# A four-layer graph network in one kernel: raw rows gathered first, a last layer of plain rows, operands in PSUM, carries kept on the chip

## The chip, the cores and the metric

One Trainium2 chip, one core. The metric is the device time of one execution, in microseconds. The kernel before was timed three times: median 5809.53 us, from 5791.1 to 5841.11 us.

## The reference

A graph has 6250 nodes with 64 values each and 106,250 edges (source, destination), of which 6250 are self loops; the edges come sorted by destination. Four layers run one after the other. After each one the result is added to the nodes' values, and each node is normalised over its 64 values.

```
layer 0:  m[e] = x[src[e]] @ W[type16[e]]              out[n] = sum of m[e] over edges into n
layer 1:  att[e] = beta * cos(x[dst[e]], x[src[e]])    out[n] = sum of softmax(att)[e] * x[src[e]]
layer 2:  e = leaky_relu(x[src]@Wl + x[dst]@Wr) . att  (6 heads), softmax over the edges into n,
          out[n] = selu(mean over heads of the sum of p[e,h] * (x[src]@Wl)[h] + bias)
layer 3:  agg[n, b] = sum of coeff[type8[e], b] * x[src[e]]   (b = 0, 1)
          out[n] = agg[n] (128 values) @ W(128 x 64) + bias + x @ loop_weight
x = layernorm(x + layer(x)), four times
```

## The kernel before

**Layout.** The edges are padded to 128 x 832: partition p holds 832 edges that follow each other in order of destination. A layer goes over them in 52 chunks of 16 columns (128 x 16 edges). The nodes lie as 128 x 49, done in 7 groups of 7 columns.

**A gather** is one indirect DMA that POOL (GpSimd) issues, in a helper at L178: it brings the rows of one column of edges, one row per partition. So each layer issues 832 of them, one after another, and POOL takes them in program order. A gather waits until the chunk's buffer is free; what frees it differs by layer.

**Sums by destination.** VectorE runs a segmented running sum along the columns: `row[j] = flag[j] * row[j-1] + row[j]`, one instruction per column (L454 in layers 0 and 3, L696 in layer 1, L1152 in layer 2), so 16 dependent steps per chunk. SyncE stores each chunk to a DRAM table (s0 to s3). A node's sum stands in the row of its last edge.

**The seam between partitions.** A node's edges may begin in one partition and end in the next. After the last chunk a "mend" puts that right: once all stores have landed, a gather of 128 rows (by the indices `fixg`) out of the table, a matmul and an addition (L477, L482), a scatter back (by `fixs`, helper L182). Then come the node gathers: 49 indirect DMAs by `endi` that fetch each node's row, and the node step (in layers 0 and 3 an addition and the normalisation, L492 to L500).

**Layer 0** first builds a table y0 of x @ W for all 16 relations (6250 x 16 rows of 64 values, 25.6 MB): TensorE transposes X (L516) and multiplies (L544), VectorE and ScalarE copy half of it each out of PSUM (L553), SyncE stores it in 24 pieces. When all have landed, the gathers of the messages begin (table row 16*src + type), into a ring of four chunk buffers. VectorE has beside the running sums a histogram of the destinations: per chunk two wide comparisons (L344, L346) and 16 small matmuls on TensorE (L352), and hashes that look whether the edge list holds each edge in both directions (L1652 to L1662). A histogram chunk is compared into the same buffers as the chunk before, so VectorE waits at L344 for TensorE's 16 matmuls.

**Layer 1** gathers rows of 65 values. Per chunk VectorE fills the destination rows (L631, 16 steps), multiplies, reduces and takes the running maximum (L650 to L670, 8 steps), weighs the rows (L684) and sums (L696). ScalarE takes the exponential (L675).

**Layer 2** is the one with dense work: TensorE transposes (L981), multiplies by Wl and Wr (L996), takes the attention products (L1012, L1027). ScalarE takes the relu out of four PSUM banks in turn (L1003) and two thirds of the weighted rows (L1138, 32 instructions a chunk); VectorE the rest (L1122, four a chunk of 1024 values) and the sums (L1152).

**Node step of layer 2** (after the mend): per group VectorE runs weights and weighted sums (L1257 to L1273, three operations of 2688 values among them), TensorE projects (L1290, L1298), VectorE finishes with selu and normalisation (L1318 to L1338); then TensorE and ScalarE build a table y3 = x @ W3 for the 8 relations of layer 3 (L1380, L1391), 12.8 MB, and VectorE adds the loop term (L1404, L1406).

**Layer 3** waits for the table y3, then gathers its rows (table row 8*src + type) and runs the running sums of 64 values (L454), as layer 0 without the histogram. Mend, node gathers and the last normalisation follow.

Of the kernel before, what the change touches and what calls it, by code (L numbers as in the profile page):

```python
# [16 lines left out]
R3 = 8  # L17
H = 6
# [9 lines left out]
NGR = CH // 4  # L28
LAM, ALP = 1.0507009873554805, 1.6732632423543772
# [42 lines left out]
def build(nc, x, src, dst, et16, et8, w0, beta, wl, wr, att, bias2, w3, coeff, hbias, loopw, out):  # L72
# [11 lines left out]
    y3 = dram("y3", (NN * R3, D))  # L84
# [3 lines left out]
    s3 = dram("s3", (EP + 1, D))  # L88
# [6 lines left out]
    with ExitStack() as ctx:  # L95
        names = ["ab", "ae", "am", "ap", "ar", "at", "ax", "bad", "bb", "edges", "f1", "f2", "fin", "fina", "flag", "fr",
# [7 lines left out]
        names += ["lin0", "lin3"]  # L104
        names += [f"g_{i}" for i in range(NX)] + [f"s_{i}" for i in range(4)] + [f"x_{i}" for i in range(3)]
# [19 lines left out]
        lower = sb("lower", [P, P])  # L125
        sm = sb("sm", [P, 32])
# [12 lines left out]
        W3 = sb("W3", [P, R3 * D + D])  # L139
# [8 lines left out]
        wb = sb("wb", [P, 2, D])  # L148
# [38 lines left out]

        def rows_view(tab, sl):
            return tab.rearrange("(p l) d -> p l d", l=NL)[:, sl, :].rearrange("p l d -> p (l d)")
# [6 lines left out]
        pidx = sm[:, 30:31].bitcast(I32)  # L196
        zt = arena(31500, CH * D)
# [8 lines left out]
        hsb = arena(19000, 64)  # L206
        xdv = xd.rearrange("(p j) d -> p j d", j=NC)
# [4 lines left out]
        sq = arena(19300, GN, D)  # L212
        mu = arena(19800, GN)
# [125 lines left out]
        def hist_v(e, c, k, ch):  # L339
            if ch == 0:  # L340
                c.hold()
            else:
                e.wait_ge(S[f"hpe{min(k, 1)}"], k // 2 * NCH + ch)
            v.tensor_tensor(ohh, bc(dhi[:, ch * CH:(ch + 1) * CH].unsqueeze(2), [P, CH, 98]),  # L344
                            bc(hi98.unsqueeze(1), [P, CH, 98]), ALU.is_equal).then_inc(S[f"hoh{min(k, 1)}"], 1)
            v.tensor_tensor(ohl, bc(dlo[:, ch * CH:(ch + 1) * CH].unsqueeze(2), [P, CH, 64]),  # L346
                            bc(lo64.unsqueeze(1), [P, CH, 64]), ALU.is_equal).then_inc(S[f"hoh{min(k, 1)}"], 1)

        def hist_t(e, k, ch):
# [4 lines left out]
            m.then_inc(S[f"hpe{min(k, 1)}"], 1)  # L354

# [74 lines left out]
        fr0 = arena(19100, D)  # L430
# [4 lines left out]
        def linear_chunk_g(e, L, tab, idx, c):  # L435
            b = c % NBUF
            buf = GB[:, b, :].rearrange("p (j d) -> p j d", j=CH)
            if c >= NBUF:
                e.wait_ge(S[f"s_{b}"], stored_before(L, b) + 16 * (c // NBUF))
                e.wait_ge(S[f"lin{L}"], lin_at(c - NBUF + 1, 0))  # L440
            for j in range(CH):
                gather(buf[:, j, :], tab, idx[:, c * CH + j:c * CH + j + 1], f"g_{b}")

        def linear_chunk_v(e, L, c):
            b = c % NBUF
            buf = GB[:, b, :].rearrange("p (j d) -> p j d", j=CH)
            prev = GB[:, (c - 1) % NBUF, :].rearrange("p (j d) -> p j d", j=CH)
            e.wait_ge(S[f"g_{b}"], gathered_before(L, b) + 16 * CH * (c // NBUF + 1))
            for j in range(CH):
                if c == 0 and j == 0:  # L450
                    continue
                if c or j > 1:
                    e.wait_ge(S[f"lin{L}"], lin_at(c, j) - 1)
                v.scalar_tensor_tensor(out=buf[:, j, :], in0=buf[:, j - 1, :] if j else prev[:, CH - 1, :],  # L454
                                       scalar=gf[:, c * CH + j:c * CH + j + 1], in1=buf[:, j, :],
                                       op0=ALU.mult, op1=ALU.add).then_inc(S[f"lin{L}"], 1)

        def linear_chunk_y(e, L, st, c):
            b = c % NBUF
            e.wait_ge(S[f"lin{L}"], lin_at(c, CH - 1))  # L460
            load(e, chunk_view(st, c), GB[:, b, :], f"s_{b}")

        Tl0 = GB[:, (NCH - 1) % NBUF, (CH - 1) * D:CH * D]

        def stored_all(e, L, n):
            for b in range(n):
                e.wait_ge(S[f"s_{b}"], stored_before(L, b) + 16 * len(range(b, NCH, n)))
# [7 lines left out]
        def mend_linear_t(e, L):  # L475
            e.wait_ge(S[f"lin{L}"], NC - 1)
            t.matmul(PS[2][:, 0:D], Cq[:], Tl0, start=True, stop=True).then_inc(S["pmd"], 1)  # L477

        def mend_linear_v(e, L):
            e.wait_ge(S["rowg"], 16 * (L + 1))  # L480
            e.wait_ge(S["pmd"], 1 + L // 3)
            v.tensor_tensor(fr0, fr0, PS[2][:, 0:D], ALU.add).then_inc(S["fr"], 1)  # L482
# [118 lines left out]
        def q1_at(c):  # L601

            return 8 * c - 1 if c else 0
# [641 lines left out]
        def weighted_v(e, q):  # L1245
# [9 lines left out]
            if q:  # L1255
                e.wait_ge(S["u"], q)
# [625 lines left out]
```

## Time and profile before

| What | Value |
|---|---|
| median of the three runs | 5809.53 us |
| profiled execution | 5813.4 us, its span 5811.6 us |
| mean granted TensorE clock | 0.617 |
| POOL busy | 3773.6 us (65%), 3641 instructions |
| VectorE (DVE) busy | 2595.6 us (45%), 6949 instructions |
| TensorE (PE) busy, weight loads (PEld) | 1449.7 us (25%), 640.6 us (11%) |
| ScalarE (ACT) busy | 1066.2 us (18%) |
| DMA moved | 511.78 MB, 88 GB/s over the span |

The table is part one of the profile's page. Busy time of POOL is the time in which it runs an instruction, here nearly always an indirect DMA's descriptors; the pause between two of them, in which the next is issued, is not busy. "Idle before" is the time an engine stood still just ahead of an instruction, with what ended it.

### The profile page before, as it was taken

What the parts mean: (1) busy time and instruction counts of PE and PEld (TensorE: products, weight loads), DVE (VectorE), ACT (ScalarE), POOL (GpSimd) and SP (SyncE); (2) the same over time, 40 slices, a digit from 0 to 9 for tenths busy, and PEclk for the clock granted to TensorE, in tenths of its full rate; (3) what the DMA queues carried; (4) which work ended last, traced back from release to release, by engine and by line L of the source; (5) the groups of instructions that cost most, each with busy time, mean ns of one, the idle gap of its engine ahead of it and who ended that gap; (6) DMA issues with size and microseconds to landing.
All of it is one profiled execution on the core that took longest, in us unless ns stands there. A gap on an engine that the chain in (4) does not pass through costs nothing.

```text
span 5811.6 us, 29259 instructions
## 1 busy us (share of the span) xinstructions
PE 1449.7 (25%) x5965; PEld 640.6 (11%) x5965; DVE 2595.6 (45%) x6949; ACT 1066.2 (18%) x3112; POOL 3773.6 (65%) x3641
## 2 busy tenths in 40 slices
PE   6000000000000000000447777778775300000000
PEld 3000000000000000000112222223224200000000
DVE  4243433334264455445226766767687322222222
ACT  2000000000000000000236666667673200000000
POOL 1766766666667676774556666667635477777775
PEclk8555555555555555555668888989887755555555
DMA  5222222221232222222114444445444221111111
GB/s 217 69 72 55 78 74 67 66 72 37 46 81 61 65 68 78 64 68 58 42 47 154 168 157 150 175 152 177 150 175 132 77 51 45 49 45 49 45 49 40
DMA packets 186876, 511.78 MB, mean 88 GB/s; under 512 B 69783, under 2 KB 72986, under 8 KB 176824
## 3 DMA queue, kind: packets, MB, share of 16 engines
q1 hardware_dynamic: 68824, 381.39, 17.5%
q0 software_dynamic: 117856, 128.36, 11.1%
q14 instruction: 144, 1.18, 0.1%
q8 instruction: 52, 0.85, 0.1%
HBM read 183.80 MB, written 325.51 MB: 88 GB/s over the span
## 4 chain that ended last, share of the span: by engine, by line
DVE 27%; PE 14%; another core or an unknown queue 13%; issue 11%; ACT 6%; POOL 4%; DMA 1%; POOLq 0%; DVEq 0%; ACTq 0%
DVE AR L454 11%; PE ps L996 7%; DVE AR L631 5%; POOL AR L178 3%; PE ps L1012 3%; DVE AR L696 3%; ACT AR L1138 2%; ACT AR L1003 2%; DVE AR L650 1%; DVE AR L652 1%; DVE AR L684 1%; PE ps L981 1%; PE ps L1027 1%; ACT AR L988 0%
## 5 line engine op out<-in xcount | busy, mean ns | idle before, releaser
L178 POOL DMA_INDIRECT AR<-xt,Si x1664 | 1743.4, 1048 | 871.6 <-issue 509.1
L178 POOL DMA_INDIRECT AR<-y,R x832 | 839.4, 1009 | 459.0 <-issue 249.9
L178 POOL DMA_INDIRECT AR<-y,I x832 | 861.2, 1035 | 354.7 <-issue 275.2
L454 DVE SCALAR_TENSOR_TENSOR AR<-AR,gf 128x64 f32<-128x64 f32 x1662 | 474.1, 285 | 1131.9 <-DVE AR L454 508.3
L996 PE MATMUL ps<-AR,WLR 128*128 128x512 f32 x1248 | 687.0, 671 | 221.4 <-issue 121.6
L1152 DVE SCALAR_TENSOR_TENSOR AR<-AR,gf 128x390 f32<-128x390 f32 x780 | 485.2, 622 | 351.9 <-ACT AR L1138 262.1
L1138 ACT ACTIVATE AR<-AR 128x64 f32<-128x64 f32 x1664 | 496.2, 347 | 0.0
L1003 ACT ACTIVATE AR<-ps 128x512 f32<-128x512 f32 x624 | 371.2, 595 | 312.8 <-remote 140.1
L631 DVE SCALAR_TENSOR_TENSOR AR<-AR,gf 128x64 f32<-128x64 f32 x831 | 234.4, 282 | 304.2 <-remote 155.6
L352 PE MATMUL ps<-AR 128*98 128x64 bf16 x832 | 80.1, 270 | 1116.9 <-DVE AR L346 971.8
L797 PE MATMUL ps<-AR,ones 128*128 128x384 f32 (+1 forms) x6 | 3.7, 758 | 1412.3 <-DVE AR L758 1412.3
L344 DVE TENSOR_TENSOR AR<-AR,hi 128x1568 bf16<-128x1568 int32 x52 | 93.5, 1799 | 548.9 <-remote 493.3
L477 PE MATMUL ps<-AR,Cq 128*128 128x64 f32 x4 | 1.4, 442 | 1165.4 <-DVE AR L454 1165.4
L996 PEld LDWEIGHTS ps<-AR,WLR 128*128 128x128 f32 x1248 | 228.5, 209 | 527.4 <-issue 361.6
L178 POOL DMA_INDIRECT AR<-s,endi x196 | 217.5, 1110 | 103.2 <-issue 56.7
L696 DVE SCALAR_TENSOR_TENSOR AR<-AR,gf 128x65 f32<-128x65 f32 x780 | 219.7, 282 | 103.2 <-remote 75.8
L1012 PE MATMUL ps<-AR,A 128*32 128x512 f32 x1248 | 236.5, 668 | 37.9 <-ACT AR L1003 37.4
L1122 DVE TENSOR_TENSOR AR<-AR 128x1024 f32<-128x1024 f32 x208 | 240.3, 1216 | 6.3 <-ACT AR L1104 6.3
L1594 ACT ACTIVATE AR<-AR 128x7 f32<-128x7 f32 x7 | 1.5, 208 | 1305.3 <-DVE AR L497 1267.7
L675 ACT ACTIVATE AR<-AR 128x17 f32<-128x17 f32 (+1 forms) x52 | 11.3, 218 | 1250.1 <-DVE AR L664 527.2
L969 DVE SCALAR_TENSOR_TENSOR AR<-AR,gf 128x64 f32<-128x64 f32 x831 | 229.9, 277 | 7.3 <-DMA AR<-xt,Dd 4.9
L1638 ACT ACTIVATE AR<-AR 128x7 f32<-128x7 f32 x7 | 1.5, 209 | 1245.3 <-DVE AR L497 1235.8
(268 smaller groups left out, 2327.2 us busy)
## 6 DMA issues: line engine op xcount, KB each, us to landing
s<-AR SPq DMA_DIRECT2D x52, 3168.0 KB
s<-AR SPq DMA_DIRECT2D x104, 512.0 KB
AR<-xd SPq DMA_DIRECT2D x104, 512.0 KB
s<-AR SPq DMA_DIRECT2D x52, 528.0 KB
xd<-AR SPq DMA_DIRECT2D x52, 512.0 KB
AR<-xt,Si POOLq DMA_INDIRECT x1664
y<-AR SPq DMA_DIRECT2D x24, 1024.0 KB, 3.9
AR<-y,R POOLq DMA_INDIRECT x832
```

The costliest lines, as they stand in the source:

```text
L178: g.indirect_dma_start(out=o, out_offset=None, in_=table, in_offset=bass.IndirectOffsetOnAxis(ap=idx, axis=0)).then_inc(S[sem], 16)
L344: v.tensor_tensor(ohh, bc(dhi[:, ch * CH:(ch + 1) * CH].unsqueeze(2), [P, CH, 98]), bc(hi98.unsqueeze(1), [P, CH, 98]), ALU.is_equal).then ...
L454: v.scalar_tensor_tensor(out=buf[:, j, :], in0=buf[:, j - 1, :] if j else prev[:, CH - 1, :], scalar=gf[:, c * CH + j:c * CH + j + 1], in1 ...
L631: v.scalar_tensor_tensor(out=XFv[:, j, :], in0=XFv[:, j - 1, :] if j else XFp[:, CH - 1, :], scalar=gf[:, c * CH + j:c * CH + j + 1], in1= ...
L696: v.scalar_tensor_tensor(out=Sv[:, j, 0:65], in0=Sv[:, j - 1, 0:65] if j else Sp[:, CH - 1, 0:65], scalar=gf[:, c * CH + j:c * CH + j + 1] ...
L969: v.scalar_tensor_tensor(out=cur[:, j, D:P], in0=cur[:, j - 1, D:P] if j else prv[:, CH - 1, D:P], scalar=gf[:, c * CH + j:c * CH + j + 1] ...
L996: t.matmul(PS[2 + k % 4][:], WLR[:, ch * P:(ch + 1) * P], XT2[:, u % 6, :], start=True, stop=True).then_inc(S["pm"], 1)
L1003: s.activation(RL2[:, u % 5, ch * 512:(ch + 1) * 512], PS[2 + k % 4][:], ACT.Relu).then_inc(S["ar"], 1)
L1012: m = t.matmul(PS[6][32 * q:32 * q + 32, :], w_, m_, start=(ch == 0), stop=(ch == 3))
L1122: v.tensor_tensor(Sv[:, :, h * 65:h * 65 + D], xsv(c)[:, :, 0:D], bc(pe_[:, h, :].unsqueeze(2), [P, CH, D]), ALU.mult).then_inc(S["p2"], 1)
L1138: s.activation(Sv[:, j, h * 65:h * 65 + D], xsv(c)[:, j, 0:D], ACT.Copy, scale=pe_[:, h, j:j + 1]).then_inc(S["ap"], 1)
L1152: m = v.scalar_tensor_tensor(out=Sv[:, j, 0:HW], in0=Sv[:, j - 1, 0:HW], scalar=gf[:, c * CH + j:c * CH + j + 1], in1=Sv[:, j, 0:HW], op0= ...
```

## The change

All parts are made together.

1. **Layer 0.** The source indices are loaded first. POOL at once gathers the raw rows of x for the first FR = 5 chunks (80 gathers); the table y0 is built at the same time, and the other 47 chunks gather from it as before. The raw rows of a chunk are multiplied by their relation's matrix on the chip: VectorE spreads each row over four slots by a mask (128 x 4096 per chunk), TensorE transposes (8) and multiplies (8) in 20 units of four columns, ScalarE copies, VectorE picks the right quarter by six predicated copies a unit. TensorE begins with this after the table. The ring grows from 4 to N0 = 8 chunk buffers. X and W0 are loaded by ScalarE's queue. From chunk 5 on two histogram chunks are done per chunk of messages; the comparisons read the ramp from PSUM.
2. **Seams of layers 0 and 3.** The mend goes: one matmul per node group carries the last row of each partition on the chip, and the node step adds it. The last chunk is worked and stored in halves.
3. **Layer 1.** The filled destination rows and the weights stand in PSUM; the multiplication is two instructions of half the size (9 steps in place of 8); ScalarE takes the exponential twice.
4. **Layer 2.** Three PSUM banks in place of four for L996 and L1003; the weights also stand in PSUM (exponential twice); TensorE waits for half chunks of gathered rows.
5. **Node step of layer 2.** Half of the heads' products go to ScalarE (21 copies with a scale, 64 values each, per group); the selu is two operations on VectorE and two on ScalarE; the order is pipelined over groups. The table y3 is gone: X itself is stored (7 stores), and the transposes and the loop term of layer 3 are worked during layer 3's chunks.
6. **Layer 3** gathers plain rows of x. Per chunk VectorE makes the two coefficients of each edge (three small operations), spreads the rows (128 x 2048, coefficients in PSUM) and runs the 16 steps on 128 values instead of 64. A chunk's store is 1 MB. At the end TensorE transposes the gathered sums and multiplies by the 128 x 64 matrix, in 8 groups, the last one split in two.

The core of the diff:

```diff
+FR = 5
+N0 = 8
+RA = 4
...
+        def raw_chunk_g(e, c, sem):
+            for j in range(CH):
+                gather(ring0(c)[:, j, :], x, Si[:, c * CH + j:c * CH + j + 1], sem)
...
+        def raw_turn_t(e, u):
+            c, q = divmod(u, 4)
+            e.wait_ge(S["rz"], c + 1)
+            if u == 0:
+                e.wait_ge(S["y0x"], len(batches))
...
+            for i in range(8):
+                m = t.transpose(PS[2 + i // 4][:, i % 4 * P:(i % 4 + 1) * P],
+                                Z0[:, c % 2, (8 * q + i) * P:(8 * q + i + 1) * P], ident[:])
+            m.then_inc(S["rt"], 1)
...
+            for i in range(4):
+                for k in range(2):
+                    m = t.matmul(PS[YB[u % 2][i // 2]][:, i % 2 * 256:(i % 2 + 1) * 256],
+                                 zT0[:, u % 2, (2 * i + k) * P:(2 * i + k + 1) * P], WAB[:, k, :],
+                                 start=(k == 0), stop=(k == 1))
...
+            for b in range(1, RA):
+                for h, (o, y, m_) in enumerate(raw_out(u, b)):
...
+                    v.copy_predicated(o, m_, y).then_inc(S["rc"], 1)
...
         def linear_chunk_g(e, tab, idx, c):
+            b = c % N0
+            buf = ring0(c)
+            if c >= N0:
+                e.wait_ge(S[f"s_{b}"], 16 * (c // N0))
+                e.wait_ge(S["lin0"], lin_at(c - N0 + 1, 0))
...
-        def mend_linear_g(e, L, st):
-            stored_all(e, L, NBUF)
-            gather(fr0, st[:], fixg[:], "rowg")
-            e.wait_ge(S["fr"], 1 * (L + 1))
-            scatter(st[:], fr0, fixs[:], "rows")
...
+            t.matmul(PS[q][:, 0:GN * D], KH[:], TL0[:, q, :], start=True, stop=True).then_inc(S["pmd"], 1)
...
-                m = v.tensor_tensor(TM1, Gv[:, :, 0:D], XFv, ALU.mult)
+                m = v.tensor_tensor(TM1[:, 8 * i:8 * i + 8, :], Gv[:, 8 * i:8 * i + 8, 0:D],
+                                    PS[2 * (c % 2) + i][:].rearrange("p (j d) -> p j d", j=8), ALU.mult)
...
-            if k >= 4:
-                e.wait_ge(S["ar"], k - 3)
+            if k >= 3:
+                e.wait_ge(S["ar"], k - 2)
...
+            for l in range(GN):
+                for h in range(HT, H):
+                    s.activation(TU[:, l, h * D:(h + 1) * D], X[:, q * GN + l, :], ACT.Copy,
+                                 scale=w3_[:, l, h:h + 1]).then_inc(S["tua"], 1)
...
+        def basis_chunk_v(e, c):
...
+            m3c.then(lambda: v.tensor_tensor(OH3, bc(E8[:, c * CH:(c + 1) * CH].unsqueeze(2), [P, CH, R3]),
+                                             bc(rel.unsqueeze(1), [P, CH, R3]), ALU.is_equal))
...
+            m3c.then(lambda: v.reduce_sum(CW3, PR3.rearrange("p b (j r) -> p b j r", r=R3), AX))
...
+                for j in range(k, k + n):
...
+                    v.scalar_tensor_tensor(out=cur[:, j, :], in0=cur[:, j - 1, :] if j else prv[:, CH - 1, :],
+                                           scalar=gf[:, c * CH + j:c * CH + j + 1], in1=cur[:, j, :],
+                                           op0=ALU.mult, op1=ALU.add).then_inc(S["lin3"], 1)
...
-            for i in range(4):
-                e.wait_ge(S[f"ys{i}"], 16 * len(range(i, (NL + 1) // 2, 4)) + 16 * NG)
+            e.wait_ge(S["xt"], T0)
             for c in range(NCH):
-                linear_chunk_g(e, 3, y3, I3, c)
-            mend_linear_g(e, 3, s3)
+                basis_chunk_g(e, c)
```

## Rows read from the trace of the kernel before

**Rows 1.** Windows by stage: length, then us (instructions) per engine, clock, DMA share, GB/s.
```profile
0.00:113.00 113.00, 91.92 (x223) 41.82 (x223) 49.22 (x83) 31.24 (x51) 1.12 (x9) 1.00 0.69 261
117.00:1303.00 1186.00, 78.53 (x816) 71.79 (x816) 432.77 (x1045) 0.00 (x0) 839.04 (x832) 0.50 0.24 68
...
1463.00:2715.00 1252.00, 1.49 (x4) 1.00 (x4) 623.00 (x2190) 11.54 (x53) 835.11 (x834) 0.50 0.26 66
...
2890.00:4361.00 1471.00, 1069.91 (x3952) 401.64 (x3952) 975.52 (x2232) 903.84 (x2757) 911.21 (x833) 0.86 0.43 150
4361.00:4565.00 204.00, 128.66 (x671) 87.94 (x671) 139.98 (x229) 76.49 (x149) 73.76 (x52) 0.83 0.39 130
4565.00:5702.00 1137.00, 0.00 (x0) 0.00 (x0) 231.21 (x813) 0.00 (x0) 861.01 (x832) 0.50 0.19 47
```

**Rows 2.** Waits of POOL in layer 0: total us, times, longest us.
```profile
POOL AR L178 <- DMA y<-AR: 112.2, 1, 112.2
POOL AR L178 <- DVE AR L454: 96.8, 15, 15.5
```

**Rows 3.** Timeline, layer 0, one histogram chunk: start, us, engine, idle before.
```profile
267.38 1.54 PE L352 MATMUL ps<-AR 128*98 128x64 bf16 x16 [42.56 <-DVE AR L346]
...
268.37 5.09 DVE L454 SCALAR_TENSOR_TENSOR AR<-AR,gf 128x64 f32<-128x64 f32 x16
309.19 1.79 DVE L344 TENSOR_TENSOR AR<-AR,hi 128x1568 bf16<-128x1568 int32 x1 [35.73 <-remote]
```

**Rows 4.** Windows at the beginning of layer 2, POOL's pause in the second.
```profile
2925.00:2990.00 65.00, 14.16 (x20) 4.78 (x20) 0.00 (x0) 5.35 (x9) 49.16 (x53) 0.54 0.14 26
2992.00:3005.00 13.00, 3.67 (x8) 0.69 (x8) 0.00 (x0) 2.24 (x4) 0.12 (x1) 0.63 0.02 3
3005.00:3045.00 40.00, 38.70 (x155) 14.72 (x155) 22.62 (x50) 30.67 (x86) 3.36 (x3) 0.96 0.10 42
```

**Rows 5.** Timeline of layer 3, VectorE early and late.
```profile
4586.08 4.46 DVE L454 SCALAR_TENSOR_TENSOR AR<-AR,gf 128x64 f32<-128x64 f32 x14 [24.59 <-DMA AR<-y,I]
...
4805.17 0.28 DVE L454 SCALAR_TENSOR_TENSOR AR<-AR,gf 128x64 f32<-128x64 f32 x1 [1.12 <-DVE AR L454]
```

**Rows 6.** Timeline, end of layer 0, POOL.
```profile
1301.81 0.94 POOL L178 DMA_INDIRECT AR<-y,R  x1 [0.30 <-issue]
1319.23 0.94 POOL L178 DMA_INDIRECT AR<-s,fixg  x1 [16.48 <-DMA s<-AR]
...
1329.20 0.98 POOL L178 DMA_INDIRECT AR<-s,endi  x1 [1.45 <-DMA s<-AR,fixs]
```

**Rows 7.** Timeline, end of layer 3.
```profile
5725.67 0.28 DVE L454 SCALAR_TENSOR_TENSOR AR<-AR,gf 128x64 f32<-128x64 f32 x1 [1.11 <-DVE AR L454]
...
5730.09 0.95 POOL L178 DMA_INDIRECT AR<-s,fixg  x1 [28.24 <-DMA s<-AR]
...
5737.60 0.97 POOL L178 DMA_INDIRECT AR<-s,endi  x1 [1.45 <-DMA s<-AR,fixs]
```

**Rows 8.** Timelines of DVE and POOL, node step of layer 2.
```profile
4393.90 0.20 DVE L1266 TENSOR_TENSOR AR<-AR 128x42 f32<-128x42 f32 x1
4394.12 2.96 DVE L1269 TENSOR_TENSOR AR<-AR 128x2688 f32<-128x2688 f32 x1
...
4394.70 3.20 POOL L178 DMA_INDIRECT AR<-s,endi  x1 [0.30 <-issue]
```

**Rows 9.** Window between layer 2's last normalisation and layer 3's first gather.
```profile
4549.00:4565.00 16.00, 11.25 (x40) 5.28 (x38) 2.62 (x6) 6.49 (x12) 0.21 (x1) 0.99 0.50 198
```

**Rows 10.** Groups of instructions on DVE, node step of layer 2: busy us, mean ns, idle before.
```profile
L1321 DVE TENSOR_TENSOR AR<-AR,X 128x448 f32<-128x448 f32 x7 | 4.4, 626 | 0.2
...
L1318 DVE TENSOR_TENSOR AR<-ps,b 128x448 f32<-128x448 f32 x7 | 4.3, 619 | 8.6 <-PE ps L1298 8.6
```

**Rows 11.** Costliest groups of the page: ScalarE's products in layer 2.
```profile
L1138 ACT ACTIVATE AR<-AR 128x64 f32<-128x64 f32 x1664 | 496.2, 347 | 0.0
```

**Rows 12.** Waits of POOL in layer 2.
```profile
POOL AR L178 <- ACT AR L1138: 234.1, 21, 48.9
```

More of the change, by code:

```diff
@@ L17 @@
 R3 = 8
+NBS = 2
 H = 6
@@ L458, in linear_chunk_y @@
[L458 to L463, printed above, removed]
+                                       op0=ALU.mult, op1=ALU.add).then_inc(S["lin0"], 1)
+        def linear_chunk_y(e, st, c):
+            n = CH // 2 if c == NCH - 1 else CH
+            for j in range(0, CH, n):
+                e.wait_ge(S["lin0"], lin_at(c, j + n - 1))
+                load(e, columns_view(st, c * CH + j, n), ring0(c)[:, j:j + n, :].rearrange("p j d -> p (j d)"), f"s_{c % N0}")
@@ L469, in mend_linear_g @@
[L469 to L482 removed]
+                e.wait_ge(S[f"s_{b}"], stored_before(L, b) + 16 * len(range(b, NCH, n)) + (halves if b == (NCH - 1) % n else 0))
@@ L572, in nodes0_v @@
             c = n0c
+            e.wait_ge(S["pmd"], 2 + q)
+            c.then(lambda: v.tensor_tensor(nb, nb, PS[q][:, 0:GN * D].rearrange("p (l d) -> p l d", l=GN), ALU.add))
             c.then(lambda: v.tensor_tensor(nb, nb, X[:, sl, :], ALU.add))
@@ L702, in layer1_v @@
                 fill1(e, 0, j)
-            for i in range(8):
+            for i in range(9):
                 soft1(e, 0, i)
@@ L1186, in layer2_a @@
                     at += 1
[L1187 to L1196 removed]
+            for c in range(NCH - 1):
                 if c == NCH - 3:
@@ new lines, in build, with s3v, basis_chunk_g @@
+        xtl = arena(8000, 2, 512)
+        T0 = NG * 16 * 3
+        def s3v(c):
+            return S3[:, c % 3, :].rearrange("p (j d) -> p j d", j=CH)
+        def basis_chunk_g(e, c):
+            b = c % NBUF
+            buf = GB[:, b, :].rearrange("p (j d) -> p j d", j=CH)
+            if c >= NBUF:
+                e.wait_ge(S["m3"], 4 * (c - NBUF + 1))
+            for j in range(CH):
+                gather(buf[:, j, :], xt3, Si[:, c * CH + j:c * CH + j + 1],
+                       "late" if c == NCH - 1 and j >= CH // 2 else f"g_{b}")
@@ new lines, in pieces_before, with ends3, ends3_g, last3_t @@
+        def pieces_before(q):
+            return sum((n + 3) // 4 for l0, n in G3[0:q])
+        def ends3(q):
+            return 3 * 16 * GN * len(range(q % 2, NG, 2)) + 16 * sum(n for l0, n in G3[q % 2:q + 1:2])
+        def ends3_g(q):
+            l0, n = G3[q]
+            for i in range(n):
+                gather(NG3[:, q % 2, i * P:(i + 1) * P], s3[:], endi[:, l0 + i:l0 + i + 1], f"nod_{q % 2}")
+        def last3_t(e):
+            e.wait_ge(S["lin3"], NC - 1)
+            t.transpose(PS[2][:, 0:P], Tl3, ident[:]).then_inc(S["pmd"], 1)
+            e.wait_ge(S["ata"], 1)
+            t.matmul(PS[2][:, P:P + D], TT3, WB[:], start=True, stop=True).then_inc(S["pmd"], 1)
@@ L1738, in _ @@
+            vc.hold()
+            e.wait_ge(S["lin0"], NC - 1)
+            for q in range(NG):
+                carried_v(e, TL0, q, Tl0)
             for q in range(NG):
@@ L1809, in _ @@
                 y0_products_t(e, u)
+            e.wait_ge(S["flag"], 1)
+            unsorted = e.value_load(flag[0:1, 0:1])
+            with e.If(unsorted != 0):
+                resort_t(e, 0)
+            raw_turn_t(e, 0)
+            for u in range(4 * FR):
+                if u + 1 < 4 * FR:
+                    raw_turn_t(e, u + 1)
+                raw_products_t(e, u)
             masks_t(e, 0)
+            carries_t(e)
             for c in range(NCH):
@@ L1815, in _ @@
             node_rows_t(e, 0)
-            mend_linear_t(e, 0)
+            for q in range(NG):
+                carried0_t(e, q)
             e.wait_ge(S["n0"], K0 * NG)
```

774 lines of the change are left out of this document (488 added, 286 removed), and 6 rows, old and new, of the table names.

## The prediction

> **What bounds the kernel now.** I read four things in turn: the windows by stage, POOL's waits, the timelines of single chunks, and the groups of the node step. The sum is made against the profiled execution, 5813.4 us (span 5811.6 us), which stands 4 us over the median of the three runs, 5809.53 us.
>
> The windows [rows 1] show four long stages, each of 832 gathers, with a different rival to POOL in each. In layers 0, 1 and 3 POOL is the busiest engine (839, 835 and 861 us of 1186, 1252 and 1137 us). In layer 2 TensorE is (1070 of 1471 us), with VectorE and ScalarE close behind. Between them lie stages in which POOL has nothing to issue: 113 us of table building at the start, 204 us of node step ahead of layer 3.
>
> POOL's own pace is 0.944 us for a gather and 0.304 us to the next [rows 6]: 1.249 us, or 1039 us for 832. The stages take 98 us (layer 3), 147 us (layer 0) and 213 us (layer 1) more. Three things make this up.
>
> First, gathers that are longer than 0.944 us. Over a stage: 839.0 - 832 x 0.944 = 54 us in layer 0, by the same sum 48 us in layer 1, 125 us in layer 2, 76 us in layer 3 [rows 1]. A gather that falls into a VectorE operation on two SBUF operands shows it: 3.20 us beside 2.96 us of L1269 [rows 8].
>
> Second, waits for buffers: 96.8 us in layer 0, in 15 pieces, all for the running sums of an older chunk [rows 2].
>
> Third, what stands behind those waits. While gathers flow, the other engines fall to a slow step. In layer 3, 14 running sums run in 4.46 us at first (0.32 us each); later one starts every 1.40 us although its data are there [rows 5]. In layer 0, 16 running sums take 5.09 us, but VectorE then stands 35.7 us for TensorE, whose 32 instructions of that chunk seem to last 1.5 us [rows 3]. At the beginning of layer 2 TensorE gets through 20 matmuls and 20 loads in 65 us while POOL gathers; POOL stands still, 13 us later the rate is 155 and 155 in 40 us [rows 4]. So a pause of POOL of some 13 us gives the other engines their speed back. I don't know what does this; the change puts far more work beside the gathers, so most of the sum hangs on it.
>
> **Part 1, layer 0.** The first gather moves from behind the table's 112.2 us wait [rows 2] to about 4 us: -112 us. The 80 raw gathers end at 4 + 80 x 1.25 = 104 us. Then POOL waits for the table. Alone, TensorE needs 92 us for it [rows 1], so it would end at about 113 us as now; beside gathers at the slow step of [rows 4] little of it would get done until 104 us, then 13 us and 92 us more: about 209 us. So the wait lies between 10 and 105 us; I take 50 us, the middle. Next, the ring: chunk 8 may be gathered once chunk 1 has its sums. A chunk of raw rows is four units of 48 instructions on TensorE (8 transposes and 8 products, each taken as a load and up to two passes). At the full rate, 310 in 40 us [rows 4], that is 25 us a chunk; with 13 us of recovery, and for five chunks, 190 us at most. At least it is zero, since chunks 5 to 7 give 48 x 1.25 = 60 us of cover for the first two. I take half, 95 us. ScalarE's copies and VectorE's picks go beside TensorE; without that cover six dependent picks of 0.3 us a unit would add 36 us, which lies within the bound.
>
> The waits of 96.8 us have their cause in the histogram. It keeps its 52 chunks but has a ring of eight and is done half way; I take 70 us, so -27 us (0 to -97). The 54 us of long gathers come from L344, L346 and the hashes; the first two have one operand in PSUM now, the hashes stay: I take two thirds off, -36 us (0 to -54). Layer 0 up to its last gather: -112 + 50 + 95 - 27 - 36 = **-30 us** (-198 to +183 with every bound at one end; those do not fall together).
>
> **Part 2, the seams.** At the end of layer 0 the mend costs from the gather at 1319.23 to the first node gather at 1329.20, 10 us [rows 6], and half a chunk of sums 8 x 0.32 = 3 us: **-13 us**. The product of the carries (7 x 0.62 us, by L1321's 626 ns for 448 values [rows 10]) lies beside the first seven node gathers. At the end of layer 3 the mend costs 7.5 us [rows 7], and half of the 16 steps at 1.40 us [rows 5] another 11 us; the longer way at the end (transposes, a copy, products ahead of the last normalisation) costs about 4 us, by seven 0.6 us operations. So **-14 us**.
>
> **Part 3, layer 1.** A third of its 48 us of long gathers, **-15 us**; bounds -48 us and +73 us (one more operation a chunk at 1.40 us, 52 times). The second exponential is on ScalarE, busy 12 us of 1252 [rows 1]. By [rows 10] an operand in PSUM costs nothing: 619 ns from PSUM (L1318) against 626 ns from SBUF (L1321).
>
> **Part 4, layer 2.** POOL isn't the bound here, so shorter gathers give nothing: POOL already waits 234 us for ScalarE's products [rows 12]. ScalarE gets one more exponential a chunk, 52 x 0.3 = +16 us. Three banks instead of four let TensorE run one block less ahead of the relu: 0 to +40 us, I take 0, since TensorE waits elsewhere too. The half chunks let TensorE begin 8 x 1.25 = 10 us earlier. **+5 us** (-50 to +50).
>
> **Part 5, node step.** VectorE, now 140 of 204 us [rows 1], loses per group half an operation of 2.96 us [rows 8], three of about 0.6 us in the selu, and two or three of the loop term, which go into layer 3, some 1.3 us: 1.5 + 1.8 + 1.3 = 4.6 us [rows 10], so 32 us for seven. The 16 us from the last normalisation to the first gather, filled by the rest of the table [rows 9], shrink to one store of X, about 4 us by the 4.1 us that the last chunk's store takes before the mend at the end of layer 3 (the last sum ends at 5725.95, POOL goes on at 5730.09 [rows 7]): -12 us. Better overlap of groups: -6 us. ScalarE pays 21 x 0.347 us [rows 11] = 7.3 us a group and loses seven copies of the table at 0.58 us, so it stays near 15 us a group, beside VectorE. **-50 us** (-30 to -65).
>
> **Part 6, layer 3.** POOL issues as many gathers as before. VectorE has 20 operations a chunk instead of 16; the four new ones and the wider sums make 9 us of work in a chunk of 22 us (5 us before), so at full speed all of it is hidden. Bounds: every gather at 1.249 us, 1039 - 1137 = -98 us; each of the 20 at 1.40 us, 28 us a chunk, 52 x (28.0 - 22.4) = +291 us. Nearest is layer 0, which has wide operations and TensorE beside the sums: 1186 us over 832, 1.426 us a gather, against 1.367 us here, which would be +49 us. Layer 0's histogram waits don't come here; I take a third, **+15 us**.
>
> **Sum:** -30 - 13 - 14 - 15 + 5 - 50 + 15 = -102 us, so 5813 - 102 = **5711 us**.
>
> **Rivals.**
> A. *The engines are not slowed at the start.* For it: layer 3 ran its first sums at 0.32 us [rows 5], and the table is built at the full clock [rows 1]. Then the table ends at 115 us and the ring never stalls: 10 and 0 in place of 50 and 95. 5711 - 135 = 5576 us.
> B. *Slower: layer 3 becomes bound by VectorE's slow step.* Twenty operations that depend on each other at 1.40 us make 28 us a chunk; the ring of four fills and POOL waits. 5711 + 276 = 5987 us. Against it: layer 1 has over 40 operations of VectorE a chunk and takes 24 us (2190 instructions [rows 1]), since POOL's pauses give speed back. The change is slower than before as soon as a chunk of layer 3 takes over 22.4 + 117/52 = 24.6 us.
> C. *The start gives back what it wins.* Table at its late end and ring at 190 us: +55 and +95, and a part of it returns because pauses speed what follows, say 60 us: 5801 us, no change. For it: [rows 4]; against it: layer 0's pauses so far are 15 us at most [rows 2].
> D. *PSUM operands do not shorten a gather.* Then -36 and -15 are 0: 5762 us. For it: layer 3 has no wide operation, and yet its gathers take 76 us over the base [rows 1]. Against it: 3.20 us beside L1269 [rows 8].
>
> The Trainium skill ("SBUF — State Buffer", Who interferes with whom) says that VectorE's second SBUF input comes through a read port shared with GpSimd, and adds, as inferred, that tensor_tensor was not seen to stall a DMA because descriptor generation needs the write side. By its inference D would hold, 5762 us; the 3.20 us beside a 2.96 us tensor_tensor [rows 8] disagree with it, so D gets little.
>
> **How the numbers follow.** Chances: forecast 0.42, A 0.18, B 0.15, C 0.15, D 0.10. The range of 8 in 10 leaves out half of B above and part of A below: 5550 to 5850 us. About 1% is what a measurement can tell from no change: 5751 to 5868 us around the median. Faster: most of the forecast (0.38), A, a part of D (0.04): 0.60. Same: the rest of these (0.10) and most of C (0.12): 0.22. Slower: B and the bad end of C: 0.18.
>
> **What would show it.** First gather near 4 us, table's last store between 115 and 210 us, POOL's waits for L454 in the first 500 us near 145 us with the table's (A: 10; C: 295). Gathers beside L344, L346 and layer 1's L650 at 0.94 us (D: over 2 us still). From layer 2's last store to layer 3's first gather some 154 us in place of 204. Layer 3's chunks at 22 to 23 us (B: 28), VectorE's steps there no more than 1.4 us apart. The prediction is wrong in its main step if layer 0's last gather comes before 1240 us or after 1305 us, and wrong in its sign if layer 3 takes over 1254 us with the rest as forecast.

## The result: slower, and most of it in layer 2

The changed kernel takes 6087.21 us (median of ten runs, 6077.03 to 6109.02), the kernel before 5810.44 us (also of ten; 5809.53 us was the median of its first three): a ratio of 1.048, 95% interval 1.045 to 1.050. The profiled execution took 6079.04 us, its span 6077.3 us, 265.7 us more than before.

The first view is the changed kernel's windows by stage, with the columns of [rows 1]. The third to sixth row are layer 1, layer 2, the node step and layer 3; the layers are bounded by their first and last gather, the node step by the gathers on either side.

```profile
8.00:108.00 100.00, 39.48 (x62) 13.63 (x62) 13.09 (x20) 5.85 (x10) 75.62 (x80) 0.63 0.33 90
192.00:1323.00 1131.00, 188.76 (x1320) 164.56 (x1320) 462.07 (x1110) 31.06 (x81) 710.38 (x752) 0.54 0.22 64
1520.00:2745.00 1225.00, 0.00 (x0) 0.00 (x0) 596.56 (x2134) 16.23 (x100) 787.99 (x833) 0.50 0.26 66
2957.00:4563.00 1606.00, 1030.89 (x3743) 405.35 (x3744) 888.86 (x2108) 834.29 (x2599) 806.29 (x832) 0.82 0.37 129
4563.00:4804.00 241.00, 131.61 (x662) 88.05 (x660) 181.59 (x310) 147.20 (x452) 72.05 (x51) 0.72 0.34 118
4804.00:5969.00 1165.00, 30.07 (x122) 25.77 (x122) 458.41 (x1016) 3.80 (x12) 797.28 (x832) 0.50 0.23 68
5969.00:6077.00 108.00, 37.96 (x166) 29.98 (x166) 54.02 (x122) 8.76 (x23) 47.86 (x50) 0.58 0.23 74
```

I cut both executions at the first and the last gather of each layer, which gives this table. It adds up to the 266 us.

| Stretch | before, us | changed, us | difference | predicted |
|---|---|---|---|---|
| start to layer 0's last gather | 1302.8 | 1322.7 | +20 | -30 |
| to layer 1's first gather | 162.1 | 197.7 | +36 | -13 |
| layer 1, first to last gather | 1214.5 | 1224.4 | +10 | -15 |
| to layer 2's first gather | 213.0 | 211.8 | -1 | 0 |
| layer 2, first to last gather | 1400.0 | 1606.2 | **+206** | +5 |
| to layer 3's first gather | 272.5 | 241.4 | -31 | -50 |
| layer 3, first to last gather | 1137.1 | 1165.0 | +28 | +15 |
| to the end | 109.7 | 108.1 | -2 | -14 |

In layer 2 POOL is busy for less time than before (806 us for 832 gathers, 911 us in [rows 1]), and yet the layer is longer. The groups of POOL say how long a gather is (line, tiles, count, busy us, mean ns, idle before):

```profile
L190 POOL DMA_INDIRECT AR<-xt,Si x2496 | 2392.1, 958 | 1652.9 <-issue 743.8 <-ACT AR L1296 554.1 <-DVE AR L836 188.2
L190 POOL DMA_INDIRECT AR<-y,R x752 | 711.6, 946 | 503.0 <-issue 228.5 <-DVE AR L514 181.8 <-DMA y<-AR 82.7
```

So the operands in PSUM did what they are for: a gather is 0.946 us long in layer 0 and 0.958 us on average in the others, close to the base of 0.944 us (in layer 2 alone 806.3/832 = 0.969 us, in place of 911.2/833 = 1.094 us). The difference is gone from POOL's busy time and stands again as waiting: 554 us for ScalarE's products in layer 2 (L1296 is the old L1138), in place of 234 us [rows 12].

What ScalarE does in that time is the finding. This is the timeline of one chunk in the middle of layer 2: start, us, engine, line, idle before and its releaser.

```profile
3703.83 1.16 POOL L190 DMA_INDIRECT AR<-xt,Si  x1 [0.30 <-issue]
3705.30 0.94 POOL L190 DMA_INDIRECT AR<-xt,Si  x1 [0.30 <-issue]
...
3714.04 0.94 POOL L190 DMA_INDIRECT AR<-xt,Si  x1 [0.30 <-issue]
...
3703.31 0.60 PE L1166 MATMUL ps<-AR,Vm 128*32 128x512 f32 x2
3703.84 0.66 PE L1135 MATMUL ps<-ident,AR 128*128 128x128 f32 x4
3713.90 0.90 PE L1181 MATMUL ps<-ident,AR 128*128 128x128 f32 x3 [9.41 <-issue]
...
3703.76 0.58 ACT L1296 ACTIVATE AR<-AR 128x64 f32<-128x64 f32 x2
3713.26 0.59 ACT L1174 COPY AR<-ps 128x512 f32<-128x512 f32 x1 [8.93 <-remote]
...
3704.91 0.28 DVE L1121 SCALAR_TENSOR_TENSOR AR<-AR,gf 128x64 f32<-128x64 f32 x1
3714.37 0.62 DVE L1310 SCALAR_TENSOR_TENSOR AR<-AR,gf 128x390 f32<-128x390 f32 x1 [9.18 <-issue]
```

From 3705.2 to 3713.3 us TensorE, ScalarE and VectorE all stand still, while POOL sends out gathers 1.25 us apart. By the trace no one of the three is working and making the others wait: ScalarE's next copy (L1174) wants TensorE's products of L1166, which end at 3703.9 us by the trace, and begins 9 us later; TensorE's L1181 then follows on that copy, and VectorE's L1310 on ScalarE's products behind it. I counted in the traces how often none of the three runs anything for over 4 us; this is called a common stall below. In layer 2 of the changed kernel that is 51 times, 423 us in all; before it is 10 times, 73 us. The 350 us between them are more than the 206 us by which the layer grew. In 46 of the 51 it is the same copy, L1174, that runs first again. The ends of matmuls are modelled in a trace, so it doesn't tell whether TensorE's last products came late or only the signal that they are done.

### The profile page after: what moved, and what is told of

It is laid out like the page before. It is cut to its first block, busy times and chain, and to the rows that moved or that the text cites. A ratio compares the mean times of both kernels' runs of the same rounds, so it can differ in the third digit from the quotient of the medians.

```text
span 6077.3 us, 31273 instructions
## 1 busy us (share of the span) xinstructions
PE 1609.0 (26%) x6525; PEld 793.2 (13%) x6525; DVE 2856.0 (47%) x7339; ACT 1113.8 (18%) x3417; POOL 3499.3 (58%) x3637
## 4 chain that ended last, share of the span: by engine, by line
DVE 28%; another core or an unknown queue 16%; issue 12%; PE 10%; ACT 6%; POOL 2%; DMA 1%; DVEq 0%; POOLq 0%; ACTq 0%
DVE AR L1589 11%; PE ps L1150 6%; DVE ps L778 5%; ACT AR L1296 3%; PE ps L1166 3%; DVE AR L847 2%; ACT AR L1157 2%; POOL AR L190 2%; DVE AR L1579 1%; DVE AR L797 1%; DVE AR L800 1%; DVE AR L835 1%; DVE ps L1571 1%; ACT AR L1142 1%
## 5 line engine op out<-in xcount | busy, mean ns | idle before, releaser
L190 POOL DMA_INDIRECT AR<-xt,Si x2496 | 2392.1, 958 | 1652.9 <-issue 743.8
L190 POOL DMA_INDIRECT AR<-y,R x752 | 711.6, 946 | 503.0 <-issue 228.5
L1310 DVE SCALAR_TENSOR_TENSOR AR<-AR,gf 128x390 f32<-128x390 f32 x780 | 484.8, 622 | 617.9 <-issue 422.9
L1150 PE MATMUL ps<-AR,WLR 128*128 128x512 f32 x1248 | 710.6, 698 | 96.9 <-issue 55.2
L1589 DVE SCALAR_TENSOR_TENSOR AR<-AR,gf 128x128 f32<-128x128 f32 x831 | 295.3, 355 | 470.1 <-DVE AR L1589 382.5
L1296 ACT ACTIVATE AR<-AR 128x64 f32<-128x64 f32 x1664 | 505.8, 357 | 0.0
L778 DVE SCALAR_TENSOR_TENSOR ps<-ps,gf,AR 128x64 f32<-128x64 f32 x831 | 243.0, 292 | 287.6 <-remote 152.8
L514 DVE SCALAR_TENSOR_TENSOR AR<-AR,gf 128x64 f32<-128x64 f32 x831 | 237.6, 286 | 263.1 <-DVE AR L514 174.7
L1150 PEld LDWEIGHTS ps<-AR,WLR 128*128 128x128 f32 x1248 | 243.4, 221 | 420.6 <-issue 299.3
L1280 DVE TENSOR_TENSOR AR<-AR,ps 128x1024 f32<-128x1024 f32 x208 | 239.5, 1214 | 6.2 <-ACT ps L1260 6.2
L1121 DVE SCALAR_TENSOR_TENSOR AR<-AR,gf 128x64 f32<-128x64 f32 x831 | 228.7, 275 | 19.2 <-remote 5.4
L364 DVE TENSOR_TENSOR AR<-AR,ps 128x1568 bf16<-128x1568 int32 x52 | 92.8, 1784 | 278.7 <-remote 255.7
L1166 PE MATMUL ps<-AR,A 128*32 128x512 f32 x1248 | 208.9, 610 | 7.3 <-ACT AR L1157 7.3
```

The source lines that it names most:

```text
L190: g.indirect_dma_start(out=o, out_offset=None, in_=table, in_offset=bass.IndirectOffsetOnAxis(ap=idx, axis=0)).then_inc(S[sem], 16)
L778: v.scalar_tensor_tensor(out=xf1(c, j), in0=xf1(c, j - 1) if j else xf1(c - 1, CH - 1), scalar=gf[:, c * CH + j:c * CH + j + 1], in1=XBv[: ...
L1121: v.scalar_tensor_tensor(out=cur[:, j, D:P], in0=cur[:, j - 1, D:P] if j else prv[:, CH - 1, D:P], scalar=gf[:, c * CH + j:c * CH + j + 1] ...
L1150: t.matmul(PS[2 + k % 3][:], WLR[:, ch * P:(ch + 1) * P], XT2[:, u % 6, :], start=True, stop=True).then_inc(S["pm"], 1)
L1166: m = t.matmul(PS[6][32 * q:32 * q + 32, :], w_, m_, start=(ch == 0), stop=(ch == 3))
L1280: v.tensor_tensor(Sv[:, :, h * 65:h * 65 + D], xsv(c)[:, :, 0:D], bc(pe_[:, h, :].unsqueeze(2), [P, CH, D]), ALU.mult).then_inc(S["p2"], 1)
```

## Experiments

Theory 1 (burst): sixteen gathers back to back stop the other engines, and the long gathers of the kernel before, a fault to be mended, had kept them apart. The rivals: the three banks (theory 2), or the second exponential (theory 3). The runs come in four groups, in which the kernel before took 5884, 5864, 5850 and 5841 us, so times are set against those; most variants were timed once, and those with an interval four times; where stages matter I read the spans of the traces.

### Operands back in SBUF

```diff
-        pw2 = PS[5][:, 0:H * (CH + 1)]
-        tmp2 = PS[5][:, 112:112 + HW]...
+        tmp2 = arena(37420, H, 65)
...
-            s.activation(pw2[:, 0:n_], pf2[:, c % 2, 0:n_], ACT.Exp).then_inc(S["ax"], 1)
...
-            pe_ = pw2[:, 0:H * CH].rearrange("p (h j) -> p h j", h=H)
+            pe_ = p2v(c)
```

> The changed kernel with the weights of layer 2's wide products back in SBUF and one exponential a chunk; the three banks and the half chunks stay. Changed kernel: 6087 us, a chunk of layer 2 every 31.4 us, 46 chunks of it; before 26.7 us. Theory 1 (burst): with PSUM operands the 16 gathers of a chunk go out back to back at 1.25 us, and TensorE, VectorE and ScalarE stand still together for 8 to 10 us in each chunk; with SBUF operands the gathers are stretched again by the wide products, the common stalls mostly go, a chunk takes 27 to 28 us, the kernel 5870 to 5950 us. Theory 2 (banks): three banks make TensorE wait for the relu; nothing changes, 6070 to 6090 us. Theory 3 (the second exponential and its single buffer hold ScalarE up): 52 x 0.3 us and its wait go, 6040 to 6070 us, the common stalls stay.

5918.81 us beside 5883.91 us. Layer 2's gathers take 1411 us, a mean gather 1.096 us, the common stalls 9 times, 56 us in all. So the +206 us hang on where the weights stand, and not on the banks, which stayed at three; the second exponential is still tied to the operands here.

### The same operands, gathers spread

```diff
             for j in range(CH):
+                if c >= NX:
+                    e.wait_ge(S["ap"], 33 * (c - NX + 1) + 2 * j)
                 gather(xsv(c)[:, j, 0:D], xt2, ...
```

> The changed kernel; in layer 2 the gather of column j of a chunk waits until ScalarE has weighed column j of the chunk that follows the buffer's last user, so the 16 gathers spread over a whole chunk instead of going out back to back. Nothing else differs: operands in PSUM, three banks, two exponentials. Theory 1 (burst): the common stalls of 8 to 10 us a chunk go or shrink to under 3 us, a chunk takes 25 to 29 us, the kernel 5800 to 5980 us. Theories 2 (banks) and 3 (second exponential): POOL's pauses only move, a chunk stays at 31.4 us or gets longer since gathers come later, 6080 to 6150 us.

5808.77 us, with everything else of the change in place, PSUM, three banks and two exponentials: 278 us less than the changed kernel. Layer 2's gathers take 1305 us, and the common stalls are 5, 30 us in all. This decides for theory 1, since a further wait on POOL can't help against slow banks or a second exponential.

### The kernel before with three banks, and with three banks and PSUM

```diff
-            if k >= 4:
-                e.wait_ge(S["ar"], k - 3)
+            if k >= 3:
+                e.wait_ge(S["ar"], k - 2)
```

> The kernel before with three PSUM banks in place of four between layer 2's products and the relu, nothing else. Theory 2 (banks): a chunk of layer 2 goes from 26.7 us to 30 us or more, the kernel from 5810 to 5960 us or more. Theory 1 (burst) and 3: TensorE waits a little more, 5810 to 5850 us.

5854.2 us beside 5883.91 us. Layer 2's gathers 1416 us (before 1400), 16 us that the banks alone could account for.

```diff
+            s.activation(pw2[:, 0:n_], pf2[:, c % 2, 0:n_], ACT.Exp).then_inc(S["ax"], 1)
...
+            pe_ = pw2[:, 0:H * CH].rearrange("p (h j) -> p h j", h=H)
```

> The kernel before with three banks and, beside them, layer 2's weights in PSUM (exponential twice), nothing else of the change. Theory 1 (burst): gathers of layer 2 at 0.95 us, common stalls of 8 to 10 us appear in each chunk, a chunk takes 30 to 32 us, the kernel 5960 to 6060 us. Theory 2: the same time as with three banks alone, plus at most 20 us. Theory 3: 15 to 50 us over three banks alone, without common stalls.

6096.2 us: layer 2's weights in PSUM, with the second exponential that goes with them, in a kernel with nothing else of the change but the banks, cost what the whole change costs. Layer 2's gathers take 1649 us, 52 common stalls, 409 us.

The same 500 us of layer 2 in six kernels, one row each; the instructions of TensorE (the first count) say how far it gets. The kernel before:

```profile
3500.00:4000.00 500.00, 383.85 (x1432) 144.12 (x1428) 349.48 (x810) 323.26 (x988) 331.61 (x300) 0.88 0.46 161
```

The changed kernel:

```profile
3500.00:4000.00 500.00, 329.31 (x1209) 129.20 (x1208) 290.45 (x683) 271.36 (x855) 248.63 (x256) 0.83 0.40 138
```

The changed kernel with SBUF operands in layer 2:

```profile
3500.00:4000.00 500.00, 380.35 (x1399) 142.85 (x1397) 342.28 (x789) 321.23 (x981) 327.30 (x294) 0.88 0.46 160
```

The changed kernel with spread gathers:

```profile
3500.00:4000.00 500.00, 403.86 (x1536) 149.71 (x1534) 378.14 (x874) 347.20 (x1093) 326.78 (x326) 0.94 0.50 173
```

The kernel before with three banks and PSUM operands:

```profile
3500.00:4000.00 500.00, 319.17 (x1181) 127.05 (x1180) 284.16 (x663) 264.69 (x826) 245.93 (x250) 0.82 0.39 136
```

The kernel before with spread gathers (below):

```profile
3500.00:4000.00 500.00, 403.59 (x1538) 147.48 (x1532) 375.69 (x868) 349.21 (x1070) 357.27 (x325) 0.92 0.51 175
```

The rows fall into three kinds. Bursts of short gathers (0.98 and 0.97 us): 1181 and 1209 matmuls. Bursts stretched by SBUF operands (1.10 and 1.09 us): 1399 and 1432. Spread: 1536 and 1538, with long gathers (357 us for 325) or short ones (327 us for 326) alike. Once gathers are spread, where the operands stand makes no difference that these rows show.

### Spread gathers in the kernel before

```diff
             for j in range(CH):
+                if c >= NX:
+                    e.wait_ge(S["ap"], 33 * (c - NX + 1) + 2 * j)
                 gather(xsv(c)[:, j, 0:D], xt2, ...
```

> The kernel before (all operands in SBUF, four banks) with one edit: in layer 2 the gather of column j waits until ScalarE has weighed column j of the chunk after the buffer's last user. Burst theory: back-to-back gathers cost the kernel before time too, layer 2's gathers take 1300 to 1350 us in place of 1400, the kernel 5710 to 5760 us. Rival (in the kernel before the wide products on SBUF operands stretch the gathers enough): 5790 to 5830 us.

5755.0 us against 5863.96 us, a ratio of 0.982 (0.977 to 0.987). Layer 2's gathers take 1309 us. The kernel before paid for its bursts too.

The same edit in the kernel with three banks and PSUM operands:

> The kernel before with three banks, layer 2's weights in PSUM, and the same spreading of layer 2's gathers. Without the spreading this was 6096 us. Burst theory: 5700 to 5770 us, common stalls of TensorE, VectorE and ScalarE under 60 us in all in place of 409 us. Rival (PSUM operands or the second exponential cost by themselves): over 5900 us.

5742.52 us beside 5863.96 us, layer 2's gathers 1303 us, stalls 37 us. By one wait the kernel that took 6096 us becomes one of the fast ones. The second exponential and the three banks, both still in it, cost nothing that shows in layer 2.

### Two bursts of eight

```diff
             for j in range(CH):
+                if c >= NX and j == CH // 2:
+                    e.wait_ge(S["ap"], 33 * (c - NX + 1) + CH)
                 gather(xsv(c)[:, j, 0:D], xt2, ...
```

> The changed kernel; in layer 2 the first eight gathers of a chunk still go out back to back, the other eight only when ScalarE has weighed eight columns of the chunk after the buffer's last user: two bursts of eight in place of one of sixteen. In the changed kernel the common stall begins some eight gathers after the burst's first. Burst theory, with a limit near eight: common stalls under 100 us in all (423 us with sixteen, 30 us fully spread), layer 2's gathers 1300 to 1380 us, the kernel 5800 to 5900 us. If any back-to-back gathers cost in proportion: half of the stalls stay, layer 2's gathers about 1450 us, the kernel 5930 us.

5869.13 us beside 5849.5 us; stalls of over 4 us 5 times, 29 us in all; layer 2's gathers 1377 us. The full stops are gone with eight, but of the 301 us between spread gathers (1305 us) and one burst (1606 us) 72 us stay, in shorter pieces. The limit near eight is half right: full stops need longer bursts, smaller losses don't. (Pauses of all three engines of 1 to 2 us come 42 times, 55 us in all, with bursts of eight, and 14 times, 19 us, with spread gathers.)

### Layer 0: a shorter lag, and no raw rows

```diff
-                e.wait_ge(S["lin0"], lin_at(c - N0 + 1, 0))
+                e.wait_ge(S["lin0"], lin_at(c - (4 if c >= 16 else N0) + 1, 0))
```

> The changed kernel with layer 2's gathers spread (5809 us so far), and in layer 0 from chunk 16 on a gather waits until VectorE is at most four chunks behind, in place of eight. In the changed kernel VectorE had 112 running sums left when layer 0's last gather had gone out, and the first node gather came 56 us later (26 us before). Theory lag-is-only-moved: layer 0's last gather comes some 20 to 30 us later, the node gathers as much sooner after it, the first gather of layer 1 is the same within 15 us. Rival (the deep ring itself costs): the first gather of layer 1 comes 20 to 40 us sooner, 5770 to 5790 us.

5832.53 us. Layer 0's last gather comes at 1394.0 us, 33 us later than in the kernel with spread gathers (1360.6 us), the first gather of layer 1 at 1571.1 us, 16 us later. About half of the 33 us comes back before layer 1, so most of the wait is only moved; the 20 to 40 us that the rival expected to win don't appear. The 16 us that stay lie within the spread between executions that is told below.

```diff
-FR = 5
-N0 = 8
+FR = 0
+N0 = 4
...
-            raw_chunk_g(e, 0, "g_0")
```

> The changed kernel with layer 2's gathers spread, and layer 0 without the raw rows: no early gathers, all 52 chunks from the table after it has landed, a ring of four; the histogram from PSUM, the halves of the last chunk and the carries on the chip stay. Theory start-gives-back: the first gather of layer 1 comes at 1435 to 1470 us (before 1465, changed 1520, with spreading 1555), the kernel 5700 to 5750 us. Rival (histogram or carries are what made layer 0 longer): first gather of layer 1 after 1500 us, the kernel 5760 us or more.

5760.2 us, 0.981 (0.977 to 0.985) of the time before. The first gather of layer 1 comes at 1495.9 us: sooner than with the raw rows (1520 us in the changed kernel, 1555 us with spread gathers), later than before (1465 us). The first expectation misses; the rival's time (5760 us or more) is met, and its first gather (after 1500 us) missed by 4 us. So the raw rows and their ring of eight, which this run drops together, cost time rather than win 30 us, but they are not all of it. Runs with the same code up to there give the size: the first gather of layer 1 comes at 1520 to 1555 us in four runs with raw rows, at 1496 and 1502 us in two without, and at 1460 to 1479 us in five runs with the old layer 0. The stretch from layer 0's last gather to layer 1's first takes 157 to 187 us in those five, whose code there is the same; this spread of 30 us between executions I can't explain.

### Spread gathers in all layers

```diff
+                if c >= NBUF and j:
+                    e.wait_ge(S[f"lin{L}"], lin_at(c - NBUF + 1, j))
                 gather(buf[:, j, :], tab, ...
...
+                if c >= 4 and j:
+                    e.wait_ge(S["t1"], 16 * (c - 4) + j)
                 gather(G1[:, c % 4, ...
```

> The kernel before with layer 2's gathers spread (0.982 of the time before) and the same idea in the other layers: the gather of column j waits for the running sum of column j of the chunk three or four back. Burst theory taken over to all layers: the slow steps of VectorE (1.40 us a running sum in layer 3) go too, layer 3's gathers take 1060 to 1120 us in place of 1137, layer 1's 1130 to 1200 in place of 1209, the kernel 0.955 to 0.975 of the time before. Rival (the slow step is another thing, set by the rate of gathers and not by bursts): layers 0, 1 and 3 within 15 us of what they were or longer, 0.98 to 0.99.

5716.1 us, 0.976 (0.971 to 0.980). Layer 1's gathers 1175 us (1209 with layer 2 alone spread), layer 0's 1177 us (1175), layer 3's 1137.4 us (1137.4). So the idea works in layer 1 and does nothing in layers 0 and 3: there the rival holds.

The edit in layer 1 alone, in the changed kernel without raw rows and with layer 2's gathers spread:

```diff
+                if c >= 4 and j:
+                    e.wait_ge(S["t1"], 16 * (c - 4) + j)
                 gather(G1[:, c % 4, ...
```

> The changed kernel without the raw rows and with layer 2's gathers spread (0.981 of the time before), and layer 1's gathers spread in the same way as in the kernel with 0.976. If layer 1's gain of some 34 us holds with operands in PSUM too: layer 1's gathers 1185 to 1205 us, 0.972 to 0.978 of the time before. If it came from gathers that were stretched by operands in SBUF: layer 1 stays at 1225 to 1235 us, 0.98 to 0.985.

5710.85 us, 0.978 (0.974 to 0.981). Layer 1's gathers take 1171 us in place of 1231 us, more than I expected, with operands in PSUM. These two versions beat both kernels: the intervals of both ratios lie below 1.

### The debt in layer 3

```diff
-                e.wait_ge(S[f"lin{L}"], lin_at(c - NBUF + 1, 0))
+                e.wait_ge(S[f"lin{L}"], lin_at(c - 1, CH - 1) if L == 3 and c % 10 == 0 else lin_at(c - NBUF + 1, 0))
```

> The kernel before with spread gathers in all layers, and in layer 3 a full stop of POOL at chunks 10, 20, 30, 40 and 50, until VectorE has summed all that was gathered; nothing else. Layer 3 without the stops: gathers 1.249 us apart for the first 180, then 1.40 us, VectorE's sums 0.32 us, then 1.40 us apart, 1137 us in all. Debt theory (gathers faster than 1.40 us run up a debt that a stop pays off): after each stop of 15 to 30 us gathers come at 1.25 us again for most of ten chunks and VectorE's sums at 0.3 us; layer 3's gathers take 1110 to 1170 us. Rival (the slow step comes on once and stays): 1.40 us after the stops too, layer 3 1210 to 1290 us.

5701.66 us beside 5840.78 us; layer 3's gathers take 1156.9 us. The edit comes on top of the spread gathers in all layers. Windows of layer 3 ahead of the first stop, and after the first and the second:

```profile
4500.00:4640.00 140.00, 0.00 (x0) 0.00 (x0) 29.52 (x103) 0.00 (x0) 105.86 (x113) 0.50 0.20 50
4700.00:4860.00 160.00, 0.00 (x0) 0.00 (x0) 33.65 (x118) 0.00 (x0) 120.99 (x129) 0.50 0.21 53
4900.00:5080.00 180.00, 0.00 (x0) 0.00 (x0) 37.28 (x130) 0.00 (x0) 136.12 (x145) 0.50 0.20 50
```

Without the stops (the kernel before with layer 2's gathers spread), early and late:

```profile
4600.00:4740.00 140.00, 0.00 (x0) 0.00 (x0) 31.20 (x109) 0.00 (x0) 105.76 (x111) 0.50 0.20 49
4760.00:5600.00 840.00, 0.00 (x0) 0.00 (x0) 170.33 (x600) 0.00 (x0) 636.04 (x600) 0.50 0.20 47
```

With stops a gather comes every 1.24 us (140/113, 160/129, 180/145); without them every 1.40 us (840/600) once the first stretch is over, and the kernel with spread gathers in all layers and no stops goes at that pace too. Each stop lasts 23 to 25 us, and the gathers from one stop to the next, 160 of them, go out 1.25 us apart. The other half of the expectation misses: VectorE's steps are at 0.32 us for the first four chunks or so after a stop and then fall back, chunk by chunk, to 0.70 and 1.40 us, while POOL keeps its pace. The stops cost 20 us more than the faster gathers win: 1157 against 1137 us. So a rate above one gather in 1.40 us looks borrowed: a stop pays it back, and nothing is won over the layer.

## Why the prediction was wrong

**The step that failed is part 4, layer 2.** It said that POOL isn't the bound, so shorter gathers give nothing, put the part at +5 us and bounded it at -50 to +50 us. Shorter gathers gave a loss of 206 us, by common stalls of 423 us where there had been 73 us. I had the evidence in hand and did not use it there: [rows 4] show, at the beginning of this very layer, TensorE at 20 matmuls in 65 us while gathers go out 1.25 us apart, and at 155 in 40 us after a pause, a factor of 13 in the rate. The step asked what shorter gathers save on POOL; it should have asked what gathers that come faster do to the others. The bound was wrong for the same reason: it summed only the terms that I had named.

**Rival D** (PSUM operands don't shorten a gather) is refuted: 958 and 946 ns. With it falls, for these gathers, the inference that I quoted from the Trainium skill ("SBUF — State Buffer", Who interferes with whom). The same section of the Trainium skill states the rule that a VectorE instruction with at most one input from SBUF, outside the modes that use two ports, does not contend with GpSimd; the 0.946 us of layer 0's gathers here agrees.

**Rival B** had the sign but not the place. Layer 3 takes 1165.0/52 = 22.4 us a chunk, with 20 operations of VectorE, not 28 us; part 6 (+15) measured +28. B's price was also counted from 22.4 us a chunk, which is 16 steps of 1.40 us; the layer before took 1137/52 = 21.9 us a chunk, so 28 us a chunk would have been +319 us and not +291 us, and the limit for "slower" 24.1 us and not 24.6 us.

**Part 1** predicted -30 and measured +20: layer 0's last gather came at 1322.7 us, past the 1305 us that the prediction had named as the sign that its main step is wrong. (In the three other runs with this layer 0 unchanged it came at 1351 to 1361 us.) Its other sign, layer 3 over 1254 us, did not appear; the change is slower all the same. The lower bound of this part, added up again from its terms, is -253 us, not -198 us. Term by term: the first gather at 8.3 us, -108 (predicted -112). The wait for the table 82.7 us (50, bounds 10 to 105): TensorE did 60 of the table's 221 matmuls and transposes while the raw gathers went out and the rest in the 77 us after them, to 185 us, so rival A, by which the table ends at 115 us, is refuted. The waits for running sums 181.8 us in place of 96.8, +85 (+95 - 27 = +68). Long gathers -52 (-36). These give +7; the other 13 us are small waits. So the wait for the table was undersized, and rival C's mechanism is there in part.

**Part 2** predicted -13 at the seam of layer 0 and measured +36 (the seam took 194 to 201 us in the four runs that have it as changed, 157 to 187 us in the five with the old one, so part of the 36 us is spread). The mend's 10 us went, but VectorE was seven chunks behind. Timelines of VectorE and POOL at that seam:

```profile
1344.90 30.52 DVE L514 SCALAR_TENSOR_TENSOR AR<-AR,gf 128x64 f32<-128x64 f32 x94 [1.11 <-DVE AR L514]
...
1321.77 0.94 POOL L190 DMA_INDIRECT AR<-y,R  x1 [0.30 <-issue]
1378.56 1.09 POOL L190 DMA_INDIRECT AR<-s,endi  x1 [55.85 <-issue]
```

111 running sums start after the last gather's end; the first 17 still go at the slow step, the other 94 run in 30.5 us, 0.32 us each. The ring of eight let POOL run ahead, and the node gathers pay for it: 55.9 us in place of 26.4 us [rows 6]. At the end of layer 3 the first node gather does come sooner (25.8 us after the last gather in place of 35.7 us, [rows 7]), but the longer way to the end takes 8 us of it: -2 in place of -14.

**Part 3** had the wrong sign: layer 1 +10 in place of -15. Its gathers did get 47 us shorter in all (835 to 788 us of POOL's time), but POOL's waits there grew from 128 to 188 us. **Part 5** had the sign, and a size at the weak end of its range: the node step -31 in place of -50.

## What to carry to other kernels

Ask of a faster transfer not only what waits for it, but what it takes from the engines that run beside it; contention that looks like waste may be pacing the machine. Where gathers come in bursts and the engines then stop together, tie each gather to the consumer's progress: one wait was worth 278 us here, and 1.8% on the kernel before, which has none of the change. In layer 0 here the deeper ring didn't remove the wait for an engine slower than the gathers; it moved most of it to the end of the layer.

## What the runs showed of the hardware

In layer 3 of the kernel before POOL keeps up gathers 1.25 us apart for some 180 of them, while VectorE's steps begin to slow after about 70. In layer 2 of the changed kernel, where the other engines run many more instructions, they stop together after about eight gathers of a burst, mostly for 8 to 10 us. A stop of POOL ends it, not at once: after layer 0's last gather VectorE goes on at 1.40 us a step for some 20 us, with no gather under way. For most of that time no DMA packet at all is moved, as this window of the changed kernel shows (12 steps of VectorE in 14 us, DMA share 0.00), so traffic of data under way at the time is not what slows it there:

```profile
1328.00:1342.00 14.00, 0.00 (x0) 0.00 (x0) 3.41 (x12) 0.00 (x0) 0.00 (x0) 0.50 0.00 0
```

In four variants of layer 3, with long gathers and with short ones, one gather took 1.37 to 1.40 us on average. What the gathers and the instructions of the other engines share is not shown by these traces, nor whether the recording of the trace itself takes part, and I leave both open.
